# A ViT tower on eight cores: middle taps of three depthwise branches on ScalarE, two mixed taps on VectorE, the gate on GpSimd, the embedding reordered

## The chip, the cores and the metric

The kernel runs on all 8 cores of one Trainium2 chip, each with its own 4 of 32 images and its own copy of the weights. No core talks to another. The time is that of the slowest core, in microseconds of the device.

## The reference, cut to what matters

The program is a patch embedding with two branches, a fusion, one attention layer and a mixture of experts. The change lies in the first two lines; `192` channels, a 7x7 grid, 4 images on a core:

```python
loc = conv(x, pl_w, pl_b, stride=16);  loc = dwconv(gelu(loc), pl_dw, pl_pw, pl_pwb)
g = gelu(conv(wavelet_packet(x), pg_w1, pg_b1));  g = gelu(dwconv(g, pg_dw, pg_pw, pg_pwb))
glob = conv(g, pg_w2, pg_b2);  gate = 0.5 * (tanh(alpha) + 1.0)
h = (1.0 - gate) * loc + gate * glob
h = relu(dwconv(h, f1...));  h = relu(dwconv(h, f2...));  h = dwconv(loc + h, f3...)
# dwconv: a depthwise 3x3 with padding 1, then a pointwise 192x192 with a bias
# behind it: layer norm, class tokens, attention, layer norm, experts
```

## The kernel before, in words

Everything is fp32 and written by hand, engine by engine: each engine runs its own list in order, and semaphores (`wait_ge`, `then_inc`) are the only order between them. There is no planner.

Channels lie on partitions. 192 channels are 128 ("A") and 64 ("P"), so each branch has a tile of its first 128 channels, GG for the global branch and GL for the local one, and the two remaining 64 share the mixed tile GM: loc on partitions 0 to 63, g on 64 to 127. A tile has 196 columns (49 places x 4 images) in two halves of 98, each followed by a line of 14 zeros, so that a shift over both halves is one access pattern of 15 lines of 14 columns.

**Embedding (TensorE, L390 to L428).** Six pieces of 128 pixels (k) are summed in PSUM. For each c of three, `embed_g(c)` is two matmuls of 128 columns, `embed_mixed(c)` four of 64 weight columns, which go in pairs into the lower and the upper half of a bank, `embed_loc(c)` two of 128. Each matmul is two records in the trace, and a pair of 64-column ones runs side by side. The weights of loc come by DMA in three parts (`plw`, L352), and `embed_mixed(c)` waits for part c. ScalarE makes GG, GM and GL from the three sums with GELU (`embedded`, L722 to L734), in this order as emb_done reaches 1, 2, 3.

**Depthwise taps.** A depthwise 3x3 has a middle tap and eight side taps (`SHIFTS`, L77). For GG and GL all run on VectorE (`depthwise_a`, L864 to L878): the middle tap writes dst (TG or TL), the side taps are added in turn to odd (OG or OL, zeroed by GpSimd) and dst, so that each waits only for the one before the last, and a sum ends it. For GM the eight side taps are matmuls against diagonal matrices DG made by GpSimd (`depthwise` on TensorE, L430), and VectorE adds the middle tap to their sum and writes TM (`middle_tap_to`, L857), at the place `between = 4` within the taps of GL.

**Order of TensorE behind the embedding.** Depthwise of GM (L465), `g_from_a` on TG (L468), `both_from_b` on TM (L471), `from_a` w2 on G2A (L498), `loc_from_a` on TL (L500), `from_p` w2 on G2P (L502). ScalarE makes G2A and G2P (L737) from the g sums, LMA and LMP from the loc sums with the gate as scale and bias (L742; it waits for gate_step 5 at L739), then LOCA and LOCP. VectorE makes CURA and CURP (L917, L921), the input of the three layers.

**The gate.** ScalarE computes tanh(alpha) into TH (L731). VectorE makes the factors from it in five steps of 128x2, each waiting for the one before, between the taps of GG and those of GL (L904 to L908).

**GpSimd** clears tiles and makes the diagonals; after the ones in KV (L1156) it waits for all branch taps (L1159) and makes the diagonals of layers 2 and 3.

The semaphore `tap` counts VectorE's taps: 10 for a branch (middle, eight, sum); TensorE, GpSimd and the later layers wait for multiples of it.

Of the kernel before, what the change touches and what calls it, by code (L numbers as in the profile page):

```python
# [16 lines left out]
G = IMG // PATCH  # L17
# [63 lines left out]
def vit_tower(nc, x, plw, w1k, had, pww, vec, bcw, cst, wqk, wout, mw1, mw2, a1, a1b, a2, gw, b2r, out_main, out_cls):  # L81
    ctx = ExitStack()
    with ctx:
        def sb(name, cols, parts=128):
            return ctx.enter_context(nc.sbuf_tensor(name, [parts, cols], F32))

        def sem(name):
            return ctx.enter_context(nc.semaphore(name))
# [23 lines left out]


        GL, GM, GG = (sb(n, 2 * (CP + LINE)) for n in ("GL", "GM", "GG"))
        TL, TG, OL, OG = (sb(n, 2 * (CP + LINE)) for n in ("TL", "TG", "OL", "OG"))
        TM = sb("TM", CA)
        G2A, G2P = sb("G2A", CA), sb("G2P", CP)
        LOCA, LOCP, LMA, LMP = sb("LOCA", CA), sb("LOCP", CP), sb("LMA", CA), sb("LMP", CP)
# [49 lines left out]
        sd_ready, haar_done, we_ready = sem("sd_ready"), sem("haar_done"), sem("we_ready")  # L168
        emb_done, gelu_ready, dwm_done, tm_ready = sem("emb_done"), sem("gelu_ready"), sem("dwm_done"), sem("tm_ready")
        tap = sem("tap")  # L170
        tanh_done, gate_step = sem("tanh_done"), sem("gate_step")
        g_done, g2_ready, w2_done, loc_done, lm_ready, loc_ready = (
            sem(n) for n in ("g_done", "g2_ready", "w2_done", "loc_done", "lm_ready", "loc_ready"))
# [74 lines left out]
        def windows(ap, dy, dx, inp):  # L248

            y0, x0 = (max(0, dy), max(0, dx)) if inp else (max(0, -dy), max(0, -dx))  # L250
            ny, nx = G - (0 if (dy, dx) == SHIFTS[0] else abs(dy)), G - abs(dx)
            return ap.rearrange("p (h y x) -> p h y x", h=2, x=LINE)[:, :, y0:y0 + ny, x0 * NP:(x0 + nx) * NP]
# [85 lines left out]

        branch_taps = 9 + 1
        p_taps = 9 + 1
        layer_taps = [2 * branch_taps + p_taps * (l + 1) for l in range(3)]

# [31 lines left out]
        def _(pe):  # L376
            def mm(out, lhsT, rhs, start, stop):
                return nc.tensor.matmul(out, lhsT, rhs, start=start, stop=stop)  # L378
# [22 lines left out]
            def embed_mixed(c):  # L401
                pe.wait_ge(ld_plw[c], 16)
                for k in (2 * c, 2 * c + 1):
                    embed(1, slice(0, DB), loc_columns(k, DA, D), k)
                    last = embed(1, slice(DB, 2 * DB), g_columns(k, 0, DB), k)
                return last

            def embed_loc(c):
                for k in (2 * c, 2 * c + 1):
                    last = embed(2, slice(0, DA), loc_columns(k, 0, DA), k)  # L410
                return last
# [9 lines left out]
            embed_g(1)  # L421
            embed_g(2).then_inc(emb_done, 1)
            embed_mixed(0)
            embed_loc(0)
            embed_mixed(1)
            embed_loc(1)
            embed_mixed(2).then_inc(emb_done, 1)
            embed_loc(2).then_inc(emb_done, 1)  # L428

            def depthwise(acc, src, f, done):  # L430

                for j, (dy, dx) in enumerate(SHIFTS):
                    last = mm(windows(acc, dy, dx, False), DG[:, f, j, :], windows(src, dy, dx, True), j == 0, j == NSH - 1)
                last.then_inc(done, 1)


# [25 lines left out]
            pe.wait_ge(dg_ready, 1)  # L462
            pe.wait_ge(lines_ready, 6)
            pe.wait_ge(gelu_ready, 2)
            depthwise(PSUM[:, DWM_BANK, 0:CA], GM[:, :], 0, dwm_done)  # L465
            pe.wait_ge(ld_pw[0], 16)
            pe.wait_ge(tap, branch_taps)
            g_from_a()  # L468
# [248 lines left out]
        def _(act):  # L717
# [11 lines left out]
            act.wait_ge(ld_vec, 16)  # L729
            a0 = VEC["alpha_A"][0]  # L730
            nc.scalar.activation(TH[:, 0:2], V[:, a0:a0 + 2], ACT.Tanh).then_inc(tanh_done, 1)  # L731
            embedded(0, GG, "bias_g")
            embedded(1, GM, "bias_mixed")
            embedded(2, GL, "bias_loc")  # L734
            for j, (dst, n, bias) in enumerate(((G2A, CA, "pgb_A"), (G2P, CP, "pgb_P"))):
                act.wait_ge(g_done, j + 1)
                nc.scalar.activation(dst[:, :], PSUM[:, G_BANKS[j], 0:n], ACT.Gelu, bias=v(bias)).then_inc(g2_ready, 1)  # L737
# [104 lines left out]
        def _(dve):  # L842
# [11 lines left out]
            def middle_tap(acc, src, f):  # L854
                nc.vector.tensor_scalar(acc, src, v(f), None, ALU.mult).then_inc(tap, 1)

            def middle_tap_to(dst, acc, src, f, done, made):  # L857

                dve.wait_ge(done, 1)
                nc.vector.scalar_tensor_tensor(out=dst, in0=padded(src), scalar=v(f), in1=in_halves(acc),  # L860
                                               op0=ALU.mult, op1=ALU.add).then_inc(made, 1)


            def depthwise_a(src, dst, odd, f, before, between):  # L864

                rows = slice(0, (2 * G + 1) * LINE)
                middle_tap(dst[:, rows], src[:, rows], f)
                for j, (dy, dx) in enumerate(SHIFTS):
                    if j == between:
                        middle_tap_to(in_halves(TM[:, :]), PSUM[:, DWM_BANK, 0:CA], GM[:, :], "dw_mixed", dwm_done, tm_ready)  # L870
                    if j > 0:
                        dve.wait_ge(tap, before + j)
                    acc = (odd, dst)[j % 2]
                    out = rows_between(acc, dy, dx, False)
                    nc.vector.scalar_tensor_tensor(out=out, in0=rows_between(src, dy, dx, True), scalar=v(f, 1 + j), in1=out,
                                                   op0=ALU.mult, op1=ALU.add).then_inc(tap, 1)
                dve.wait_ge(tap, before + 9)
                nc.vector.tensor_tensor(dst[:, rows], dst[:, rows], odd[:, rows], ALU.add).then_inc(tap, 1)  # L878

            def depthwise_p(src, dst, odd, f, before):  # L880
# [8 lines left out]

            dve.wait_ge(lines_ready, 8)  # L890
            dve.wait_ge(gelu_ready, 1)
            depthwise_a(GG[:, :], TG[:, :], OG[:, :], "dw_g", 0, None)

            steps = [0]

            def step(ins):
                steps[0] += 1
                ins.then_inc(gate_step, 1)
                dve.wait_ge(gate_step, steps[0])

            dve.wait_ge(tanh_done, 1)
            dve.wait_ge(ld_vec, 16)
            p0, q0 = VEC["plb_A"][0], VEC["b2_A"][0]
            step(nc.vector.tensor_scalar(TH[:, 2:4], TH[:, 0:2], 1.0, 0.5, ALU.add, ALU.mult))  # L904
            step(nc.vector.tensor_scalar(TH[:, 4:6], TH[:, 2:4], -1.0, 1.0, ALU.mult, ALU.add))
            step(nc.vector.tensor_tensor(TH[:, 6:8], TH[:, 2:4], V[:, q0:q0 + 2], ALU.mult))
            step(nc.vector.tensor_tensor(TH[:, 0:2], TH[:, 4:6], V[:, p0:p0 + 2], ALU.mult))
            step(nc.vector.tensor_tensor(TH[:, 8:10], TH[:, 0:2], TH[:, 6:8], ALU.add))  # L908


            dve.wait_ge(gelu_ready, 3)
            depthwise_a(GL[:, :], TL[:, :], OL[:, :], "dw_loc", branch_taps, 4)


            dve.wait_ge(w2_done, 1)
# [206 lines left out]
        @block.gpsimd  # L1122
        def _(gp):
            for ap in (GM, GG, GL, *CURA):
                gp.memset(zero_lines(ap[:, :]), 0.0).then_inc(lines_ready, 1)
            for ap in (OG, OL):
                gp.memset(ap[:, :], 0.0).then_inc(lines_ready, 1)
            gp.memset(EPSC[:, :], EPS)
            for h in range(2):
                gp.memset(TAPA[2][:, TR * h + CP:TR * (h + 1)], 0.0)  # L1130
            gp.memset(TAPP[2][:, CP:], 0.0)
            for l in range(3):
                gp.memset(ODD[l][:, :], 0.0)
# [164 lines left out]
```

## Time and profile before

| | us |
|---|---|
| median of 3 runs | 80.13 (79.86 to 80.42) |
| the profiled execution, its time | 80.08 |
| its span on the slowest core (core 4) | 78.3 |
| spans of the eight cores | 77.6 to 78.3 |
| PE busy | 70.2 (90%) |
| VectorE (DVE) busy | 39.6 (51%) |
| ScalarE (ACT) busy | 26.7 (34%) |
| GpSimd (POOL) busy | 10.9 (14%) |

The time is the whole execution, the span runs from the first to the last instruction on a core; 1.8 us lie around it. Busy shares are averages over the whole span. The chain of waits goes back from the last instruction to whatever released each step; "issue" in it is time in which an engine waited for nothing that the profile shows. The number beside PE in a time line counts records, two for each matmul in fp32; a few may be missing.

### The profile page before, as it was taken

The page shows a single profiled execution, that of the slowest core. Times are in us where ns is not written, and L with a number is a line of the kernel's source. Part 1 is how long each engine was busy: PE and PEld are TensorE (multiplying, and loading weights), DVE is VectorE, ACT ScalarE, POOL GpSimd, SP SyncE. Part 2 cuts the span into 40 slices and gives each one's busy share as a digit, 9 for nine tenths or more (in the row PEclk, how much of TensorE's full clock was granted, in tenths as well). Part 3 has the DMA queues.
Part 4 walks back from the last instruction along what each step waited for, and adds up shares of the span by engine and source line. Part 5 has one row for each costly group of instructions (what it writes and reads, how often), then busy time and mean ns, then how long its engine had stood idle before and what let it go on. Part 6 is the DMA issues. An engine that isn't in the chain of part 4 may idle for free.

```text
span 78.3 us, 1446 instructions; the slowest of 8 cores (77.6 to 78.3 us)
## 1 busy us (share of the span) xinstructions
PE 70.2 (90%) x546; PEld 52.4 (67%) x546; DVE 39.6 (51%) x155; ACT 26.7 (34%) x64; POOL 10.9 (14%) x36
## 2 busy tenths in 40 slices
PE   3999879999998989998996999898988999999950
PEld 3855557769567769886984855686457953898710
DVE  1033112976927939296885389844754740432030
ACT  1602222022225044200238564968137894200000
POOL 6619075000050050000000000000410000000000
PEclk9999999999999999999999999999999999999998
DMA  0999899999999999789999600000000000001100
GB/s 12 242 155 224 247 283 327 348 274 239 309 173 244 235 204 220 192 202 236 452 420 376 224 24 0 4 0 0 8 0 0 0 0 0 8 0 50 50 0 9
DMA packets 3772, 11.73 MB, mean 150 GB/s; under 512 B 669, under 2 KB 2709, under 8 KB 3541
## 3 DMA queue, kind: packets, MB, share of 16 engines
q1 hardware_dynamic: 3478, 11.53, 54.5%
q10 hardware_dynamic: 288, 0.12, 0.5%
q8 instruction: 4, 0.07, 0.3%
q14 instruction: 2, 0.02, 0.1%
HBM read 11.44 MB, written 0.22 MB: 149 GB/s over the span
## 4 chain that ended last, share of the span: by engine, by line
PE 58%; DVE 17%; DMA 9%; ACT 9%; issue 3%; SPq 2%; DVEq 0%; ACTq 0%
PE PSUM L378 53%; DMA W1K<-w1k 9%; DVE ODD L851 2%; DVE TAPP L851 2%; DVE ST L943 2%; ACT P L785 2%; ACT L767 2%; PE PSUM L675 1%; DVE MX L1016 1%; PE PSUM L575 1%; SPq L350 1%; SPq L349 1%; DVE P L1019 1%; ACT KV L794 1%; PE PSUM L590 1%
## 5 line engine op out<-in xcount | busy, mean ns | idle before, releaser
L378 PE MATMUL PSUM<-WARM 128*128 128x256 f32 x40 | 11.6, 437 | 1.3 <-DVE WARM L843 1.3
L378 PEld LDWEIGHTS PSUM<-WARM 128*128 128x128 f32 x40 | 8.6, 222 | 3.4 <-DVE WARM L843 1.3
L378 PE MATMUL PSUM<-CURA,DG 128*128 128x144 f32 (+2 forms) x48 | 7.2, 303 | 0.6 <-ACT CURA L755 0.3
L378 PE MATMUL PSUM<-X,WE 128*128 128x196 f32 (+1 forms) x48 | 7.6, 343 | 0.0
L378 PEld LDWEIGHTS PSUM<-CURA,DG 128*128 128x128 f32 x48 | 6.7, 189 | 1.1 <-issue 0.9
L378 PEld LDWEIGHTS PSUM<-X,WE 128*128 128x128 f32 (+1 forms) x48 | 5.4, 162 | 2.3 <-issue 1.8
L1139 POOL TENSOR_SCALAR_AFFINE_SELECT DG<-V 128x1024 f32<-128x1024 f32 x4 | 4.4, 1091 | 18.1 <-DVE TL L878 9.1
L848 DVE TENSOR_TENSOR SD<-W1K 128x192 f32<-128x192 f32 x6 | 1.9, 354 | 7.1 <-DMA W1K<-w1k 7.1
L1166 POOL TENSOR_TENSOR H2B<-H,BC 128x192 f32<-128x192 f32 x2 | 1.2, 588 | 27.4 <-DVE H L1035 27.4
L378 PE MATMUL PSUM<-X2T,MW 96*128 96x180 f32 x24 | 4.2, 321 | 0.5 <-ACT X2T L828 0.5
L761 ACT ACTIVATE DEV<-MV,EPSC 128x1 f32<-128x1 f32 x6 | 1.6, 290 | 8.8 <-DVE MV L947 8.8
L378 PE MATMUL PSUM<-MW,HIDT 128*128 128x192 f32 x24 | 4.2, 326 | 0.0
L378 PEld LDWEIGHTS PSUM<-X2T,MW 96*128 96x128 f32 x24 | 3.6, 188 | 0.8 <-issue 0.8
L378 PE MATMUL PSUM<-SD,HAD 128*128 128x384 f32 x6 | 3.3, 633 | 0.9 <-DVE SD L848 0.8
L378 PEld LDWEIGHTS PSUM<-MW,HIDT 128*128 128x128 f32 x24 | 3.9, 190 | 0.0
L728 ACT ACTIVATE WE<-PSUM 128x384 f32<-128x384 f32 x3 | 1.5, 491 | 6.9 <-PE PSUM L378 6.9
L378 PE MATMUL PSUM<-A,TOK 97*32 97x384 f32 (+3 forms) x48 | 3.7, 436 | 0.0
L851 DVE SCALAR_TENSOR_TENSOR ODD<-CURP,V,ODD 128x84 f32<-128x84 f32 (+1 forms) x12 | 3.5, 295 | 0.0
L851 DVE SCALAR_TENSOR_TENSOR TAPP<-CURP,V,TAPP 128x72 f32<-128x72 f32 (+1 forms) x12 | 3.5, 289 | 0.0
L378 PE MATMUL PSUM<-A,HX 128*32 128x192 f32 x60 | 3.1, 328 | 0.0
L378 PE MATMUL PSUM<-XT,WQK 96*128 96x204 f32 x12 | 2.3, 342 | 0.6 <-ACT XT L771 0.6
L1007 DVE TENSOR_SCALAR BD<-KT,CST 128x204 f32<-128x204 f32 (+1 forms) x8 | 2.0, 316 | 1.7 <-ACT KT L775 1.7
(165 smaller groups left out, 117.4 us busy)
## 6 DMA issues: line engine op xcount, KB each, us to landing
A<-a SPq DMA_DIRECT2D x2, 2880.0 KB, 32.0
MW<-mw SPq DMA_DIRECT2D x2, 576.0 KB, 18.5
PW<-pww SPq DMA_DIRECT2D x2, 448.0 KB, 8.5
X<-x SPq DMA_DIRECT2D x3, 196.0 KB, 5.6
W1K<-w1k SPq DMA_DIRECT2D x3, 192.0 KB, 5.0
WE<-plw SPq DMA_DIRECT2D x3, 192.0 KB, 7.7
BC<-bcw SPq DMA_DIRECT2D x1, 384.0 KB, 9.7
WQK<-wqk SPq DMA_DIRECT2D x1, 288.0 KB, 10.2
```

The source lines that it names most:

```text
L349: sp.dma_start(W1K[:, c, :, :], w1k[:, c, :, :]).then_inc(ld_w1[c], 16)
L378: return nc.tensor.matmul(out, lhsT, rhs, start=start, stop=stop)
L728: nc.scalar.activation(g_weights(c), PSUM[:, HAAR_BANK[c], 0:2 * D], ACT.Copy).then_inc(we_ready, 1)
L761: nc.scalar.activation(DEV[:, NU * i + u:NU * i + u + 1], MV[:, (NU * i + u) * 2 + 1:(NU * i + u + 1) * 2], ACT.Sqrt, bias=EPSC[:, :]).the ...
L767: nc.scalar.activation(DEV[:, 3 * NU + 2:3 * NU + 3], EPSC[:, :], ACT.Exp)
L785: nc.scalar.activation(at, at, ACT.Exp, scale=SCALE).then_inc(p_ready, 1)
L848: nc.vector.tensor_tensor(SD[:, c, m, :], W1K[:, c, 0, :], W1K[:, c, 1, :], op).then_inc(sd_ready, 1)
L851: nc.vector.scalar_tensor_tensor(out=out, in0=window(src, dy, dx, True), scalar=v(f, 1 + SHIFTS.index((dy, dx))), in1=out, op0=ALU.mult, o ...
L943: nc.vector.bn_stats(ST[:, (NU * i + u) * 6:(NU * i + u + 1) * 6], src).then_inc(stats[i], 1)
L1007: nc.vector.tensor_scalar(BD[0:parts, h, k, :, :], KT2[0:parts, k, :, 0, 0:S], CST[0:parts, C_HEAD + h:C_HEAD + h + 1], None, ALU.mult).th ...
L1139: gp.affine_select(DG[:, k, :, :], w, [[0, NSH], [-1, 128]], ALU.is_equal, 0.0, base=0, channel_multiplier=1).then_inc(dg_ready, 1)
L1166: gp.tensor_tensor(H2B[:, tile_rows(u)], H2[:, tile_rows(u)], MB2, ALU.add).then_inc(h2b_ready, 1)
```

## The change

1. The embedding runs g, then all three mixed parts, then all three loc parts.
2. The middle taps of GG, GM and GL are made by ScalarE: a Copy with the tap as scale, over 210 columns, right behind each GELU, into TG, OM (a new tile) and TL. It waits for its own GELU. VectorE's branch starts with side tap 0 (into odd) and waits for the copy ahead of side tap 1 (into dst). A branch counts 9 taps.
3. TensorE does six of the eight side taps of GM; the last two, (1, -1) and (1, 1), are added by VectorE to OM between the two branches, the second waiting for the first. `mixed_sum` adds OM to TensorE's sum and writes TM, at the same place as `middle_tap_to` before.
4. The five gate steps move from VectorE to GpSimd, behind the ones in KV and ahead of its wait for the taps. VectorE waits for gate_step 5 ahead of CURA.

```diff
-        branch_taps = 9 + 1
+        branch_taps = 8 + 1
+        mixed_on_pe = NSH - 2
...
             embed_mixed(0)
+            embed_mixed(1)
+            embed_mixed(2).then_inc(emb_done, 1)
             embed_loc(0)
-            embed_mixed(1)
             embed_loc(1)
-            embed_mixed(2).then_inc(emb_done, 1)
             embed_loc(2).then_inc(emb_done, 1)
...
-            depthwise(PSUM[:, DWM_BANK, 0:CA], GM[:, :], 0, dwm_done)
+            depthwise(PSUM[:, DWM_BANK, 0:CA], GM[:, :], 0, dwm_done, mixed_on_pe)
...
-            embedded(0, GG, "bias_g")
-            embedded(1, GM, "bias_mixed")
-            embedded(2, GL, "bias_loc")
+            act.wait_ge(lines_ready, 3)
+            for j, (src, dst, bias, f) in enumerate(((GG, TG, "bias_g", "dw_g"), (GM, OM, "bias_mixed", "dw_mixed"),
+                                                     (GL, TL, "bias_loc", "dw_loc"))):
+                embedded(j, src, bias)
+                act.wait_ge(gelu_ready, j + 1)
+                nc.scalar.activation(dst[:, 0:ROW_COLS], src[:, 0:ROW_COLS], ACT.Copy, scale=v(f)).then_inc(mid_ready, 1)
...
+            def line_tap(acc, src, f, j):
+                dy, dx = SHIFTS[j]
+                out = rows_between(acc, dy, dx, False)
+                return nc.vector.scalar_tensor_tensor(out=out, in0=rows_between(src, dy, dx, True), scalar=v(f, 1 + j), in1=out,
+                                                      op0=ALU.mult, op1=ALU.add)
+
+            def mixed_sum():
+
+                dve.wait_ge(dwm_done, 1)
+                dve.wait_ge(mixed_tap, NSH - mixed_on_pe)
+                nc.vector.tensor_tensor(in_halves(TM[:, :]), in_halves(PSUM[:, DWM_BANK, 0:CA]), padded(OM[:, :]), ALU.add).then_inc(tm_ready, 1)
...
-            def depthwise_a(src, dst, odd, f, before, between):
-
-                rows = slice(0, (2 * G + 1) * LINE)
-                middle_tap(dst[:, rows], src[:, rows], f)
-                for j, (dy, dx) in enumerate(SHIFTS):
+            def depthwise_a(src, dst, odd, f, before, middle, between):
+
+                for j in range(NSH):
                     if j == between:
-                        middle_tap_to(in_halves(TM[:, :]), PSUM[:, DWM_BANK, 0:CA], GM[:, :], "dw_mixed", dwm_done, tm_ready)
-                    if j > 0:
-                        dve.wait_ge(tap, before + j)
...
+                        mixed_sum()
+                    if j == 1:
+                        dve.wait_ge(mid_ready, middle)
+                    if j > 1:
+                        dve.wait_ge(tap, before + j - 1)
+                    line_tap((odd, dst)[j % 2], src, f, j).then_inc(tap, 1)
+                dve.wait_ge(tap, before + NSH)
...
-            depthwise_a(GG[:, :], TG[:, :], OG[:, :], "dw_g", 0, None)
...
+            depthwise_a(GG[:, :], TG[:, :], OG[:, :], "dw_g", 0, 1, None)
+
+            dve.wait_ge(mid_ready, 2)
+            for n, j in enumerate(range(mixed_on_pe, NSH)):
+                if n > 0:
+                    dve.wait_ge(mixed_tap, n)
+                line_tap(OM[:, :], GM[:, :], "dw_mixed", j).then_inc(mixed_tap, 1)
 
             dve.wait_ge(gelu_ready, 3)
-            depthwise_a(GL[:, :], TL[:, :], OL[:, :], "dw_loc", branch_taps, 4)
+            depthwise_a(GL[:, :], TL[:, :], OL[:, :], "dw_loc", branch_taps, 3, 4)
+
+
+            dve.wait_ge(gate_step, 5)
...
+            gp.wait_ge(tanh_done, 1)
+            p0, q0 = VEC["plb_A"][0], VEC["b2_A"][0]
+            step(gp.tensor_scalar(TH[:, 2:4], TH[:, 0:2], 1.0, 0.5, ALU.add, ALU.mult))
+            step(gp.tensor_scalar(TH[:, 4:6], TH[:, 2:4], -1.0, 1.0, ALU.mult, ALU.add))
+            step(gp.tensor_tensor(TH[:, 6:8], TH[:, 2:4], V[:, q0:q0 + 2], ALU.mult))
+            step(gp.tensor_tensor(TH[:, 0:2], TH[:, 4:6], V[:, p0:p0 + 2], ALU.mult))
+            step(gp.tensor_tensor(TH[:, 8:10], TH[:, 0:2], TH[:, 6:8], ALU.add))
+
             gp.wait_ge(tap, 2 * branch_taps)
```

## Rows read from the trace of the kernel before

**Rows 1.** The page: the chain that ended last, by engine.

```profile
PE 58%; DVE 17%; DMA 9%; ACT 9%; issue 3%; SPq 2%; DVEq 0%; ACTq 0%
```

**Rows 2.** Chain of waits in order of time: start, us, what.

```profile
11.80 9.28 PE PSUM L378 x65
...
21.59 2.66 PE PSUM L378 x20
```

**Rows 3.** PE in windows of 0.1 us: start, us from first to last, records.

```profile
12.85 0.50 PE L378 MATMUL PSUM<-X,WE 128*64 128x196 f32 x4
13.71 0.49 PE L378 MATMUL PSUM<-X,WE 128*128 128x196 f32 x2
```

**Rows 4.** Windows by block: length; PE, PEld, DVE, ACT, POOL busy; PEclk, DMA.

```profile
12.63:13.44 0.81, 0.81 (x9) 0.48 (x8) 0.17 (x1) 0.42 (x1) 0.29 (x3) 1.00 1.01 370
13.44:14.30 0.86, 0.86 (x6) 0.63 (x4) 0.86 (x4) 0.00 (x0) 0.00 (x0) 1.00 1.03 368
...
16.79:17.56 0.77, 0.77 (x6) 0.74 (x5) 0.51 (x4) 0.42 (x1) 0.00 (x0) 1.00 1.01 224
```

**Rows 5.** PE in order of time, behind the embedding.

```profile
19.24 0.41 PE L378 MATMUL PSUM<-GM,DG 128*128 128x144 f32 x2
...
19.73 0.81 PE L378 MATMUL PSUM<-TG,PW 128*128 128x196 f32 x6
20.50 0.93 PE L378 MATMUL PSUM<-TM,PW 64*128 64x196 f32 x12
...
22.52 0.92 PE L378 MATMUL PSUM<-TL,PW 128*128 128x196 f32 x6
```

**Rows 6.** ScalarE: timeline, then groups by form (count, busy, mean ns).

```profile
16.91 0.42 ACT L724 ACTIVATE GM<-PSUM,V 128x196 f32<-128x196 f32 x1 [3.75 <-PE PSUM L378]
17.76 0.43 ACT L724 ACTIVATE GL<-PSUM,V 128x196 f32<-128x196 f32 x1 [0.43 <-PE PSUM L378]
...
23.22 0.51 ACT L742 ACTIVATE LMA<-PSUM,TH 128x196 f32<-128x196 f32 x1 [1.40 <-PE PSUM L378]
...
L785 ACT ACTIVATE P<-P 128x204 f32<-128x204 f32 x2 | 0.7, 374 | 1.0 <-DVE P L1019 0.9
...
L745 ACT ACTIVATE LOCA<-PSUM,V 128x196 f32<-128x196 f32 x1 | 0.4, 421 | 0.0
```

**Rows 7.** VectorE: timeline, last a group of the later stage.

```profile
13.27 0.33 DVE L855 TENSOR_SCALAR TG<-GG,V 128x210 f32<-128x210 f32 x1 [3.12 <-ACT GG L724]
...
16.45 0.16 DVE L904 TENSOR_SCALAR TH<-TH 128x2 f32<-128x2 f32 x1
...
18.30 0.33 DVE L855 TENSOR_SCALAR TL<-GL,V 128x210 f32<-128x210 f32 x1 [0.90 <-ACT GL L724]
18.54 0.42 DVE L875 SCALAR_TENSOR_TENSOR OL<-GL,V,OL 128x196 f32<-128x196 f32 x1
18.87 0.39 DVE L875 SCALAR_TENSOR_TENSOR TL<-GL,V,TL 128x168 f32<-128x168 f32 x1
...
19.93 0.42 DVE L860 SCALAR_TENSOR_TENSOR TM<-GM,V,PSUM 128x196 f32<-128x196 f32 x1
...
21.62 0.38 DVE L878 TENSOR_TENSOR TL<-TL,OL 128x210 f32<-128x210 f32 x1
...
L1035 DVE TENSOR_TENSOR H<-PSUM,H 128x192 f32<-128x192 f32 x2 | 0.7, 342 | 1.2 <-PE PSUM L378 1.2
```

**Rows 8.** Loads: issue of plw, its time to landing, and that of A.

```profile
L352 SPq DMA_DIRECT2D WE<-plw x3: 432/432/1360, 3.6 to 4.6; - x3
...
DMA to landing us min/median/max: 7.4/7.7/8.4
...
A<-a SPq DMA_DIRECT2D x2, 2880.0 KB, 32.0
```

**Rows 9.** GpSimd: the two last memsets, and the group of H2B.

```profile
12.64 0.33 POOL L1156 MEMSET KV<- 64x24 f32 x2
...
L1166 POOL TENSOR_TENSOR H2B<-H,BC 128x192 f32<-128x192 f32 x2 | 1.2, 588 | 27.4 <-DVE H L1035 27.4
```

More of the change, by code:

```diff
@@ L40 @@
 CT = 32
+ROW_COLS = (2 * G + 1) * LINE
 NQ = 128 // CT
@@ L114, in vit_tower @@
         GL, GM, GG = (sb(n, 2 * (CP + LINE)) for n in ("GL", "GM", "GG"))
-        TL, TG, OL, OG = (sb(n, 2 * (CP + LINE)) for n in ("TL", "TG", "OL", "OG"))
+        TL, TG, OL, OG, OM = (sb(n, 2 * (CP + LINE)) for n in ("TL", "TG", "OL", "OG", "OM"))
         TM = sb("TM", CA)
@@ L170, in vit_tower @@
         tap = sem("tap")
+        mid_ready, mixed_tap = sem("mid_ready"), sem("mixed_tap")
         tanh_done, gate_step = sem("tanh_done"), sem("gate_step")
@@ L423, in _, with depthwise @@
             embed_mixed(0)
+            embed_mixed(1)
+            embed_mixed(2).then_inc(emb_done, 1)
             embed_loc(0)
-            embed_mixed(1)
             embed_loc(1)
-            embed_mixed(2).then_inc(emb_done, 1)
             embed_loc(2).then_inc(emb_done, 1)
-            def depthwise(acc, src, f, done):
-                for j, (dy, dx) in enumerate(SHIFTS):
-                    last = mm(windows(acc, dy, dx, False), DG[:, f, j, :], windows(src, dy, dx, True), j == 0, j == NSH - 1)
+            def depthwise(acc, src, f, done, n=NSH):
+                for j, (dy, dx) in enumerate(SHIFTS[:n]):
+                    last = mm(windows(acc, dy, dx, False), DG[:, f, j, :], windows(src, dy, dx, True), j == 0, j == n - 1)
                 last.then_inc(done, 1)
@@ L861, in middle_tap_to @@
                                                op0=ALU.mult, op1=ALU.add).then_inc(made, 1)
-            def depthwise_a(src, dst, odd, f, before, between):
-                rows = slice(0, (2 * G + 1) * LINE)
-                middle_tap(dst[:, rows], src[:, rows], f)
-                for j, (dy, dx) in enumerate(SHIFTS):
+            def depthwise_a(src, dst, odd, f, before, middle, between):
+                for j in range(NSH):
                     if j == between:
-                        middle_tap_to(in_halves(TM[:, :]), PSUM[:, DWM_BANK, 0:CA], GM[:, :], "dw_mixed", dwm_done, tm_ready)
-                    if j > 0:
-                        dve.wait_ge(tap, before + j)
[L873 to L877, printed above, removed]
+                        mixed_sum()
[5 more added lines that the diff above has]
+                dve.wait_ge(tap, before + NSH)
+                rows = slice(0, ROW_COLS)
                 nc.vector.tensor_tensor(dst[:, rows], dst[:, rows], odd[:, rows], ALU.add).then_inc(tap, 1)
@@ L891, in _ @@
             dve.wait_ge(gelu_ready, 1)
-            depthwise_a(GG[:, :], TG[:, :], OG[:, :], "dw_g", 0, None)
[L894 to L908, printed above, removed]
+            depthwise_a(GG[:, :], TG[:, :], OG[:, :], "dw_g", 0, 1, None)
[4 more added lines that the diff above has]
+                line_tap(OM[:, :], GM[:, :], "dw_mixed", j).then_inc(mixed_tap, 1)
             dve.wait_ge(gelu_ready, 3)
-            depthwise_a(GL[:, :], TL[:, :], OL[:, :], "dw_loc", branch_taps, 4)
+            depthwise_a(GL[:, :], TL[:, :], OL[:, :], "dw_loc", branch_taps, 3, 4)
+            dve.wait_ge(gate_step, 5)
             dve.wait_ge(w2_done, 1)
@@ L1158, in _, with step @@
             gp.sem_inc(pads, 1)
+            steps = [0]
+            def step(ins):
+                steps[0] += 1
+                ins.then_inc(gate_step, 1)
+                gp.wait_ge(gate_step, steps[0])
+            gp.wait_ge(tanh_done, 1)
[5 more added lines that the diff above has]
+            step(gp.tensor_tensor(TH[:, 8:10], TH[:, 0:2], TH[:, 6:8], ALU.add))
             gp.wait_ge(tap, 2 * branch_taps)
```

## The prediction

> **What bounds the kernel now.** I read the page first: PE is busy for 90% of a span of 78.3 us, and the chain of waits gives PE 58% of it and VectorE 17% [rows 1]. The chain in order of time then shows that from 11.80 to 21.08 us it is PE alone, 65 matmul records in a row; with one GELU between them another 2.66 us of PE follow from 21.59 [rows 2]. So the stretch that the change touches lies wholly on the path that sets the end, and PE's own order and count decide it, not VectorE.
>
> The PE timeline shows why that stretch is long. Inside a block the records follow each other at 0.16 us: two starts lie within 0.49 us where one lasts 0.33 (two pairs within 0.50 for the 64-column ones, which run in pairs) [rows 3]. Four such steps are 0.66 us. But a block of embed_mixed (12.63 to 13.44) takes 0.81 us, and one of embed_loc between two mixed ones (13.44 to 14.30) takes 0.86 [rows 4]. Each passage between 64-column and 128-column matmuls costs extra, 0.15 + 0.20 = 0.35 us for a mixed and a loc block together. The last loc block, which is followed by 128-column work, takes 0.77. I call T the start of both_from_b, the first matmul on TM: 20.50 us now [rows 5]. Everything behind it (G2A, w2, CURA, the three layers) follows by semaphores and not by time.
>
> VectorE and ScalarE: GL's GELU ends at 17.76 + 0.43 = 18.19; VectorE then runs the middle tap at 18.30, side taps at 18.54, 18.87, 19.18 and 19.51, TM's step at 19.93 (0.42) and TL's sum at 21.62 [rows 6, 7]. TM ends at 20.35 and PE takes it 0.15 us later. PE shows no idle time between g_from_a (19.73 to 20.50, 0.77) and T either [rows 5], so at T both were level: whoever shortens only one of them gains next to nothing.
>
> **The change part by part.**
>
> Order of the embeddings. Mixed, loc, mixed, loc, mixed, loc becomes three mixed, three loc. Two of the three mixed-loc pairs of passages vanish: 2 x 0.35 = 0.70 us (0.69 with unrounded starts). Three mixed blocks end at 12.63 + 3 x 0.81 - 2 x 0.15 = 14.76, three loc blocks at 14.76 + 0.86 + 0.86 + 0.77 - 2 x 0.20 = 16.85; with unrounded starts 16.87 instead of 17.56. Bounds: 0, if the passages cost nothing that another place does not pay, and 0.70; the rows repeat three times, so I take 0.69. GM's GELU started 0.12 us after the end of its block, so it comes at 14.89 (16.91 now), GL's at 17.76 - 0.69 = 17.07. The third mixed block needs plw part 2 at 14.0: it was issued by 4.6 and lands 7.4 to 8.4 us later, at 13.0 [rows 8]. One microsecond is left; costs nothing.
>
> Depthwise of the mixed tile on PE. Two of eight taps go, the last four of 16 records; the first of the four starts at 19.24, 1.68 after the block's start [rows 5]. It starts at 16.87 (GM has been ready since 15.32), so g_from_a follows at 18.55, and with its 0.77 PE is free for T at 19.32.
>
> Middle taps. VectorE loses a TENSOR_SCALAR of 0.33 us (0.245 of its queue) from each branch. ScalarE gains three copies of 128x210. No copy with a scale from a tile from SBUF is in the trace. Nearest from below: P<-P, 128x204 from SBUF, 0.37; from above: LMA with scale and bias both from tiles, 0.51, against LOCA with one such operand, 0.42 [rows 6]. So 0.37 + 0.01 + 0.09 = 0.47. GG, GM and GL are written by the instruction just ahead, so each copy waits for it, 0.04 us. ScalarE: 13.20 to 13.67, 15.36 to 15.83, 17.53 to 18.00; what is queued behind each is the next GELU, which is due 1.2 us later or more, and after the third G2A at 20.1. Free for ScalarE.
>
> The Trainium skill, "ScalarE: Activation LUTs", section "Rules for kernel authors", says to put a multiply on VectorE and not on ScalarE. Were it kept there, the tap would start at 17.60 and side tap 1 at 18.18, 0.58 behind it as now [rows 7], so T would be 0.14 later than by the copy: the row speaks for the move, though only by as much. By the same page's figures (186 ns, 93 for each pointer operand, 0.833 per element) the copy is an estimated 0.45 us, which would leave the sum as it is.
>
> VectorE, branch g. It has the pattern of branch loc from a middle tap at 13.27 on, 0.10 behind the end of GG's GELU [rows 7]. Side tap 0 takes that place; tap 1, at 13.27 + 0.58 = 13.85 now, comes when the copy is in, 13.71. All behind it is 0.14 earlier and the queue free at 16.31, where the first gate step stood at 16.45. PE wants TG at 18.55. Free.
>
> Gate operations. Five steps from 16.45 to 17.40 leave VectorE [rows 7]. On GpSimd they stand between the two KV memsets (12.64 to 12.97) and the wait for the taps. Their price there is not shown; 0.14 (one memset of 64x24) to 0.59 (H2B, 128x192) each [rows 9], taken as 0.2 as two columns are nearest the memset: done by about 14.1, at 0.65 with waits by 16.3. LMA (23.22 now, 22.2 then) needs them; the diagonal behind them waits for TL's sum at 21 anyway. Free.
>
> Two mixed taps on VectorE. The first needs OM (15.83) and the queue (16.31): 16.31, 0.39 long as such a tap of 168 columns; the second waits for it, 0.03 as the gate steps do (16.45 + 0.16, next 16.65): 16.73, queue free 0.30 later, at 17.03. GL comes at 17.53. Hidden with 0.50 us to spare; without the cover it would cost 0.72.
>
> Branch loc and TM. Tap 0 at 17.53, tap 1 when the copy is in: 18.04; taps 2 and 3 at 18.35 and 18.68 (the spacings 0.31, 0.33, 0.30 of rows 7), the sum into TM at 18.98. PE's dwm_done comes about 0.2 behind the end of its block (TM's step at 19.93, block to 19.73), at 18.75, and is no longer what TM waits for. mixed_sum is a TENSOR_TENSOR with one PSUM operand, 0.34 for 192 columns [rows 7], so 0.35 where 0.42 stood. With the 0.15 of today's handing over, T = 18.98 + 0.35 + 0.15 = 19.48. VectorE, not PE (19.32), is then the later one, through GL, its copy and three taps.
>
> **Sum.** T moves from 20.50 to 19.48: 1.02 us. Behind it: w2 from G2A begins 1.09 after T [rows 2], loc_from_a (22.52 now) 0.93 later, at 21.50 [rows 5]. TL's sum came 1.69 after TM's step, now 1.65 as that step is shorter: 18.98 + 1.65 + 0.38 = 21.01, in time by half a microsecond; it is what is late next. CURA and all behind follow with the same shift. Loads: the last two of A land at about 14.5 + 32 = 47 us [rows 8], and experts run from 59; none comes onto the path. Gain 1.0 us against the profiled execution's 80.08 (its span 78.3 and 1.8 around it), 0.05 under the median of 80.13: 79.1 us. Bounds of this case: the copy between 0.37 and 0.51 moves T by -0.10 or +0.04, the handing over by 0.1, PE's bound is another -0.16 at most, and the three runs lie within 0.3 of their median: 78.8 to 79.4.
>
> **Rivals.**
>
> (a) GpSimd's steps hold VectorE. From 13.05 on, the side taps of g, each with two tensor inputs in SBUF, run beside five GpSimd operations that read SBUF. No row shows such a pair: GpSimd does nothing between its KV memsets and the end of the branches. Up to 0.50 us of hold is hidden by VectorE's pause before GL; at 5 x 0.2 = 1.0 us T comes 0.5 later: 79.6. The Trainium skill, "SBUF — State Buffer", section "Who interferes with whom", says that a VectorE instruction with two SBUF inputs and a GpSimd one that reads SBUF exclude each other for the whole instruction; by it this case holds. Chance 0.13.
>
> (b) The same hold with H2B's length, 5 x 0.59 = 2.95 us: minus 0.50 hidden, T is 2.45 later than forecast, gain -1.4: 81.5. It decides from a hold of 1.5 us on (0.50 + 1.02). Against it: H2B has 192 columns and two inputs, these have two columns. Chance 0.05.
>
> (c) The passages are not saved, because the blocks were long for another reason (weights, the wait on a load). Then GL comes at 17.76, T at 20.17: gain 0.33, 79.75. Against it: the 0.81 and 0.86 repeat, and no wait stands in them. Chance 0.08.
>
> (d) T moves, the end does not: a later stretch waits for something fixed in time that the trace does not show, or PE's granted clock, 1.00 in every stretch here [rows 4], falls somewhere. 80.1. Chance 0.12.
>
> **How the numbers follow.** Forecast 0.62, (a) 0.13, (b) 0.05, (c) 0.08, (d) 0.12. What a measurement can tell from no change is 1%, 79.33 and below for faster, 80.93 for slower. The forecast gives 0.55 to faster and 0.07 to the same, (a) 0.04 to faster, (c) and (d) the same, (b) slower, with 0.01 from (d): faster 0.59, same 0.35, slower 0.06. The range takes the forecast, (a) and (c): 78.8 to 79.9.
>
> **What would show it.** Right: mixed matmuls in one run of 12 steps from 12.6 to 14.8, the depthwise from 16.9, TM's sum near 19.0, both_from_b near 19.5 with PE idle about 0.2 us before it, TL in time, later stretches unchanged in length. Wrong: gaps inside the mixed run; taps of g longer than 0.39 to 0.42 between 13 and 15 us, or their spacings; a copy over 0.55; the chain going over VectorE by TL instead of by TM; a gate step after 22.

## The result, and the profile after

The kernel after takes 0.987 of the time of the one before (95% interval 0.9824 to 0.9916), 1.04 us of 80.1; the median of its six runs is 79.74 us (78.82 to 81.95), beside 80.23 for six of the kernel before. The ratio leaves out the disturbed runs of both, in which some cores are late or at a lower clock, and the medians do not. Further runs of both, on another chip, had medians of 80.53 (8 runs) against 81.41 (11).

In the profiled execution, 80.25 us, two cores are late before the changed stretch is reached. On core 2 VectorE's last pair of additions on W1K starts at 10.57 us (9.07 on core 4). On core 7 TensorE's matmuls take nearly twice as long until about 11 us. I therefore read core 4, the one shown of before. The spans and granted clocks by core of after, then two of the matmuls that keep TensorE busy, on core 7 and, below, on core 4:

```profile
core 2: 78.4 us, clock 0.997
...
core 4: 76.9 us, clock 0.995
core 5: 76.8 us, clock 1.000
...
core 7: 78.5 us, clock 1.000
...
9.99 1.00 PE L381 MATMUL PSUM<-WARM 128*128 128x256 f32 x2
```

```profile
7.86 0.59 PE L381 MATMUL PSUM<-WARM 128*128 128x256 f32 x2
```

The page is of core 7, so its totals carry that delay (PE 70.6 us busy, before 70.2) and can't be used for the gain.

TensorE on core 4, by windows and then in order of time (windows: length, PE busy, PEclk, DMA share, GB/s):

```profile
12.17:14.30 2.13, 2.13 (x25) 1.00 1.05 319
14.30:16.40 2.10, 2.10 (x14) 1.00 1.02 320
...
16.40 1.84 PE L381 MATMUL PSUM<-GM,DG 128*128 128x196 f32 x12
18.08 0.81 PE L381 MATMUL PSUM<-TG,PW 128*128 128x196 f32 x6
19.02 0.93 PE L381 MATMUL PSUM<-TM,PW 64*128 64x196 f32 x12
...
21.03 0.92 PE L381 MATMUL PSUM<-TL,PW 128*128 128x196 f32 x6
```

The three mixed blocks take 2.13 us and the three loc blocks 2.10, together 4.23, where the six blocks of [rows 4] took 4.93. The depthwise has 12 records.

ScalarE on core 4:

```profile
12.34 0.42 ACT L727 ACTIVATE GG<-PSUM,V 128x196 f32<-128x196 f32 x1 [1.05 <-PE PSUM L381]
...
14.43 0.42 ACT L727 ACTIVATE GM<-PSUM,V 128x196 f32<-128x196 f32 x1 [1.16 <-PE PSUM L381]
14.88 0.47 ACT L740 ACTIVATE OM<-GM,V 128x210 f32<-128x210 f32 x1
16.60 0.43 ACT L727 ACTIVATE GL<-PSUM,V 128x196 f32<-128x196 f32 x1 [1.25 <-PE PSUM L381]
17.06 0.47 ACT L740 ACTIVATE TL<-GL,V 128x210 f32<-128x210 f32 x1
```

VectorE on core 4:

```profile
15.91 0.82 DVE L866 SCALAR_TENSOR_TENSOR OM<-GM,V,OM 128x168 f32<-128x168 f32 x2
17.07 0.42 DVE L866 SCALAR_TENSOR_TENSOR OL<-GL,V,OL 128x196 f32<-128x196 f32 x1 [0.34 <-ACT GL L727]
17.57 0.39 DVE L866 SCALAR_TENSOR_TENSOR TL<-GL,V,TL 128x168 f32<-128x168 f32 x1
...
18.52 0.35 DVE L873 TENSOR_TENSOR TM<-PSUM,OM 128x196 f32<-128x196 f32 x1
...
20.14 0.38 DVE L894 TENSOR_TENSOR TL<-TL,OL 128x210 f32<-128x210 f32 x1
...
22.45 0.42 DVE L925 SCALAR_TENSOR_TENSOR CURA<-PSUM,TH,LMA 128x196 f32<-128x196 f32 x1 [1.93 <-PE PSUM L381]
```

Cores differ in when their loads come, so I measure from the start of GG's GELU. Of before, core 4, that row and the one of CURA are:

```profile
12.74 0.42 ACT L724 ACTIVATE GG<-PSUM,V 128x196 f32<-128x196 f32 x1 [0.99 <-PE PSUM L378]
...
23.88 0.42 DVE L917 SCALAR_TENSOR_TENSOR CURA<-PSUM,TH,LMA 128x196 f32<-128x196 f32 x1 [1.88 <-PE PSUM L378]
```

D, from there to the first matmul on TM, is 20.50 - 12.74 = 7.76 before [rows 5] and 19.02 - 12.34 = 6.68 after, and within 0.01 the same on all eight cores of both. CURA comes 11.14 and 10.11 behind GG's GELU. The chain of waits of core 4 shows the new release: before, 65 records in a row and then G2A's GELU [rows 2]; now

```profile
11.34 7.56 PE PSUM L381 x58
18.89 0.12 issue
19.02 0.58 PE PSUM L381 x3
19.60 0.02 issue
19.62 0.43 ACT G2A L743
```

PE runs out at 18.89 and stands for 0.12 us until VectorE's sum into TM (18.52 + 0.35) is handed over.

### The profile page after: what moved, and what is told of

Read it like the earlier page. It is cut to its first block, busy times and chain, and to the rows that moved or that the text cites. A ratio compares the mean times of both kernels' runs of the same rounds, so it can differ in the third digit from the quotient of the medians.

```text
span 78.5 us, 1442 instructions; the slowest of 8 cores (76.7 to 78.5 us)
## 1 busy us (share of the span) xinstructions
PE 70.6 (90%) x542; PEld 53.5 (68%) x542; DVE 39.1 (50%) x150; ACT 28.1 (36%) x67; POOL 11.9 (15%) x41
## 4 chain that ended last, share of the span: by engine, by line
PE 63%; DVE 17%; ACT 9%; DMA 5%; issue 3%; DVEq 0%; ACTq 0%
PE PSUM L381 59%; DMA W1K<-w1k 5%; DVE ODD L857 2%; DVE TAPP L857 2%; DVE ST L951 2%; ACT P L791 2%; ACT L773 2%; PE PSUM L678 1%; DVE MX L1024 1%; PE PSUM L578 1%; DVE P L1027 1%; ACT KV L800 1%; PE PSUM L593 1%; DVE SD L854 1%; DVE H L1043 1%
## 5 line engine op out<-in xcount | busy, mean ns | idle before, releaser
L381 PE MATMUL PSUM<-WARM 128*128 128x256 f32 x40 | 12.9, 474 | 1.2 <-DVE WARM L849 1.2
L381 PEld LDWEIGHTS PSUM<-WARM 128*128 128x128 f32 x40 | 9.3, 240 | 4.0 <-issue 1.5
L381 PE MATMUL PSUM<-X,WE 128*128 128x196 f32 (+1 forms) x48 | 6.9, 335 | 0.0
L381 PE MATMUL PSUM<-SD,HAD 128*128 128x384 f32 x6 | 3.9, 749 | 0.6 <-DVE SD L854 0.6
L866 DVE SCALAR_TENSOR_TENSOR OG<-GG,V,OG 128x196 f32<-128x196 f32 (+2 forms) x4 | 1.6, 406 | 4.5 <-ACT GG L727 4.5
```

Of the source, the lines that this page charges most:

```text
L866: return nc.vector.scalar_tensor_tensor(out=out, in0=rows_between(src, dy, dx, True), scalar=v(f, 1 + j), in1=out, op0=ALU.mult, op1=ALU.add)
```

## The experiments

Each table row is from the trace of a core at full granted clock in that stretch; "time" is the ratio to the kernel before with its interval, where it was timed.

| kernel | D | CURA | time |
|---|---|---|---|
| before | 7.76 | 11.14 | 1 |
| the order alone | 7.06 | 10.45 | 0.995 (0.990 to 1.000) |
| after, old order | 7.58 | 11.02 | 0.991 (0.986 to 0.996) |
| after, eight taps on TensorE | 6.97 | 10.44 | 0.998 (0.994 to 1.003) |
| after, gate on VectorE | 7.06 | 10.50 | 0.990 (0.981 to 0.998) |
| after, middle taps of GG and GL on VectorE | 6.75 | 10.18 | |
| after | 6.68 | 10.11 | 0.987 (0.982 to 0.992) |
| after, sum into TM one tap earlier | 6.48 | 9.95 | 0.981 (0.978 to 0.985) |
| after, three mixed taps, sum two taps earlier | 6.20 | 9.78 | 0.988 (0.983 to 0.993) |
| before, passages doubled | 9.13 | 12.52 | |

The runs came on four chips. On that of the first four experiments, four to six of eight cores were granted 0.81 of the clock from 15 or 16 us on, most of them for 5 to 6 us, and two cores of experiment 1 for about 15. Their ratios are blurred by it, so I go by the distances of the trace.

**1. The order of the embedding alone.**

```diff
 (the kernel before)
             embed_mixed(0)
+            embed_mixed(1)
+            embed_mixed(2).then_inc(emb_done, 1)
             embed_loc(0)
-            embed_mixed(1)
             embed_loc(1)
-            embed_mixed(2).then_inc(emb_done, 1)
             embed_loc(2).then_inc(emb_done, 1)
```

> The kernel before with the new order of the embedding alone (three mixed blocks, then three loc blocks). Measure D: from the start of GG's GELU to T, the first matmul on TM; 7.76 us before and 6.68 after on every core. If two passages between 64-column and 128-column matmuls cost 0.35 us each, D falls by 0.69 to 7.07, since VectorE and PE move together, and the time by 0.7 us (ratio 0.991). If the blocks are long for another reason, D stays at 7.76 and the ratio is 1.00.

D is 7.06 and CURA 10.45. The order alone gives 0.69 to 0.70 us; rival (c) falls. Core 6:

```profile
11.54 0.42 ACT L724 ACTIVATE GG<-PSUM,V 128x196 f32<-128x196 f32 x1 [0.99 <-PE PSUM L378]
...
18.60 0.93 PE L378 MATMUL PSUM<-TM,PW 64*128 64x196 f32 x12
```

Two other reasons for the long blocks can be looked at. A passage also changes the bank of PSUM, and `embed_mixed` waits for a part of plw. The bank costs nothing: from the last loc matmul to the first of the depthwise it changes too, at equal width, and of the kernel before, core 4, the rows are

```profile
17.23 0.49 PE L378 MATMUL PSUM<-X,WE 128*128 128x196 f32 x2
17.56 0.62 PE L378 MATMUL PSUM<-GM,DG 128*128 128x196 f32 x3
```

The second record of the first row starts at 17.23 + 0.49 - 0.33 = 17.39, and 17.56 is 0.17 behind it, a step as within a block. The waits cost nothing either: they still stand between the three mixed blocks of after, which take 2.13 us, three times 0.66 and one passage of 0.15.

**2. The other parts with the old order.** The diff of 1, backwards, in the kernel after.

> The kernel after with the old order of the embedding. If the parts simply add, D is 6.68 + 0.69 = 7.37 and 0.4 us of the gain stays. By VectorE's queue it is less: GM's GELU comes 4.17 behind GG's, OM's copy ends at 5.10, the two mixed taps hold the queue until 5.86, past GL's GELU (5.45), so the taps of GL start late and T comes at 7.64: only 0.1 us of the gain is left (ratio to before 0.998). The order is then what gives the two mixed taps their cover.

D 7.58, CURA 11.02: 0.12 us is left at CURA of the 0.34 that adding would leave (1.03 - 0.69). VectorE of core 6, where GG's GELU starts at 12.34:

```profile
17.41 0.82 DVE L866 SCALAR_TENSOR_TENSOR OM<-GM,V,OM 128x168 f32<-128x168 f32 x2 [1.42 <-ACT OM L740]
18.14 0.41 DVE L866 SCALAR_TENSOR_TENSOR OL<-GL,V,OL 128x196 f32<-128x196 f32 x1
```

It idles 1.42 us for OM, and then the mixed taps stand in front of GL, whose GELU had ended at 17.73. With GM 2.17 us ahead of GL the two taps lie in a pause; with 0.85 they don't. The measured ratio, 0.991, is better than the trace's 0.998. On its four cores at the lower clock CURA comes 0.30 to 0.48 us later than on the others, where the kernel before loses 0.81 to 1.06 (experiment 10, on another chip); that would lower the ratio, but is not shown to be the reason.

**3. Eight side taps on TensorE.**

```diff
 (the kernel after)
-        mixed_on_pe = NSH - 2
+        mixed_on_pe = NSH
...
-                dve.wait_ge(mixed_tap, NSH - mixed_on_pe)
```

> The kernel after with all eight side taps of the mixed tile on TensorE again. PE then binds T: the depthwise starts 4.06 behind GG's GELU and lasts 2.17, g_from_a 0.77, so D is 7.00, 0.32 more than after (ratio to before 0.991). If VectorE alone set T, as the forecast has it for six taps, and PE had room, D would stay at 6.68; if the two taps were of no use at all the time would be that of after, 0.987.

D 6.97: PE binds, and the two taps moved give 0.29 us. The ratio, 0.998, is 0.7% worse than 0.991 expected, which its interval leaves out. On the four cores of the die at 0.81, D was 7.67 to 7.72 and CURA 0.8 us later than on the others; but the kernel before loses as much at CURA there (0.81 to 1.06), so the lower clock does not explain it. Why the time does not follow the trace stays open.

**4. The gate on VectorE.** The five steps stand again between GG's taps and the mixed ones, on VectorE.

> The kernel after with the five gate steps on VectorE again, between the taps of GG and the two mixed ones. They take 0.97 us of a pause that is 0.35 to 0.45 long, so the taps of GL start 0.56 later; 0.18 of that lies beside the copy of the middle tap, which they wait for anyway: D 7.06, 0.38 more than after. If the pause were to hide all of it, D stays at 6.68; if none, 7.65.

D 7.06 to 7.07. The gate's move is worth 0.38 us here, as its 0.97 us no longer fits in a pause of 0.34.

**5. The middle taps of GG and GL on VectorE.**

```diff
 (the kernel after)
+                if j == 1:
                     act.wait_ge(gelu_ready, j + 1)
                     nc.scalar.activation(dst[:, 0:ROW_COLS], src[:, 0:ROW_COLS], ACT.Copy, scale=v(f)).then_inc(mid_ready, 1)
...
+                nc.vector.tensor_scalar(dst[:, 0:ROW_COLS], src[:, 0:ROW_COLS], v(f), None, ALU.mult).then_inc(vmid, 1)
                 for j in range(NSH):
```

> The kernel after with the middle taps of GG and GL on VectorE again; ScalarE keeps the copy for the mixed tile. D (GG's GELU to the first matmul on TM) is 6.68 after. GL's GELU ends 4.69 behind GG's; the middle tap would start at 4.79 and the first tap that needs it 0.58 later, at 5.37 instead of 5.23: D 6.82. If a ScalarE copy of 0.47 us were a loss against VectorE's 0.33, D would fall below 6.68; if VectorE's queue has no room for two more operations, it is above 7.0.

D 6.75: the copies on ScalarE give 0.07 us, half of the 0.14 expected. Core 4, where GL's GELU starts at 16.08 and ends at 16.51:

```profile
16.54 0.33 DVE L885 TENSOR_SCALAR TL<-GL,V 128x210 f32<-128x210 f32 x1 [0.19 <-ACT GL L727]
16.79 0.42 DVE L867 SCALAR_TENSOR_TENSOR OL<-GL,V,OL 128x196 f32<-128x196 f32 x1
```

The tap starts 0.03 behind the GELU and not 0.10 as before. In the kernel before that instruction carried two waits (the GELU, and the last gate step); with one, 0.07 is gone. So half of what the copies seemed to give comes from taking the gate steps out of the way. Experiment 3 shows the same: there the waits for OM and for the GELU stand together ahead of GL's first operation, and it starts 0.10 behind the GELU, where after, with one wait, has 0.03.

**6. The passages doubled, in the kernel before.**

```diff
-            embed_mixed(0)
-            embed_loc(0)
...
+            for c in range(CIN):
+                for i in range(2):
+                    last = embed_mixed_part(c, i)
...
+                    last = embed_loc(c, (i,))
```

`embed_mixed_part(c, i)` is the pairs of 64-column matmuls of k = 2c + i alone, `embed_loc(c, (i,))` the 128-column matmul of the same k.

> The kernel before, mixed and loc matmuls changing places after every k, six mixed and six loc blocks where there were three of each; no more matmuls than before. If each pair of passages costs 0.35 us, the start of the depthwise goes from 4.82 to 5.86 behind GG's GELU and D from 7.76 to 8.80. If the blocks were long for another reason, the depthwise stays at 4.82.

GL's GELU comes 6.07 us behind GG's (18.62 - 12.55) instead of 5.02: the passages cost 1.05 for three more pairs, 0.35 each. D is 9.13, 0.33 more than expected. Of this 0.26 is the depthwise, which starts at 6.12 and not 5.86, as it waited for GM: GM's GELU comes at 5.55 with one loc block of two records left behind it, and ends at 5.98. The other 0.07 is lost within the depthwise. ScalarE's rows:

```profile
12.55 0.42 ACT L731 ACTIVATE GG<-PSUM,V 128x196 f32<-128x196 f32 x1 [0.99 <-PE PSUM L378]
18.11 0.42 ACT L731 ACTIVATE GM<-PSUM,V 128x196 f32<-128x196 f32 x1 [5.13 <-PE PSUM L378]
18.62 0.43 ACT L731 ACTIVATE GL<-PSUM,V 128x196 f32<-128x196 f32 x1
```

The Trainium skill, "TensorEngine Tiling (Array Packing)", section "Key Properties", says of a change of tiling mode that it drains the TensorE. The rows agree in that a passage costs time, 0.35 us a pair for these fp32 matmuls of 196 columns; they do not show the drain itself.

**7. Three mixed taps on VectorE, the sum two taps earlier.**

```diff
 (the kernel after)
-        mixed_on_pe = NSH - 2
+        mixed_on_pe = NSH - 3
...
-            depthwise_a(GL[:, :], TL[:, :], OL[:, :], "dw_loc", branch_taps, 3, 4)
+            depthwise_a(GL[:, :], TL[:, :], OL[:, :], "dw_loc", branch_taps, 3, 2)
```

> The kernel after with three mixed taps on VectorE, five on TensorE, and the sum into TM ahead of GL's side tap 2 instead of 4. PE is free for T at 4.06 + 1.40 + 0.77 = 6.22, VectorE has TM in time (5.66 + 0.5), so D is 6.22 instead of 6.68. But TL then ends 8.31 behind GG's GELU and loc_from_a, due 2.01 behind T, at 8.23, waits 0.1 to 0.2: CURA comes at 9.83 instead of 10.11. Ratio to before 0.984. If VectorE's queue is full already, CURA stays at 10.11 or comes later.

D 6.20, CURA 9.78: 0.33 us ahead of after by the trace. The ratio is no better than after's, 0.988. In its profile three of eight cores come 0.1 to 0.7 us late to GG's GELU (3.38 to 3.94 behind VectorE's last pair of additions, elsewhere 3.27; two cores each of before, of after and of experiment 8 do too, so it is hardly of this kernel). The profile does not say why, and why the time does not follow the trace stays open.

**8. The sum into TM one tap earlier.** The last argument of that call is 3 instead of 4, and nothing else.

> The kernel after with the sum into TM ahead of GL's side tap 3 instead of 4. If VectorE is what T waits for, as forecast, T moves up until PE itself is the later one, at 4.06 + 1.68 + 0.77 = 6.51: D 6.51, CURA 9.94. If PE was the later one already, D stays at 6.68.

D 6.48, CURA 9.95. That T moved by 0.20 for moving one instruction of VectorE shows that VectorE and not PE was the later one. The time is 0.981 of before (0.978 to 0.985), median 78.79 us. By the trace it is 0.16 us, 0.2%, ahead of after and 0.17 us behind experiment 7. That its ratio is the lowest of all is not explained by this; the interval overlaps with after's.

**9. Large additions on GpSimd.**

```diff
 (the kernel after)
+            gp.wait_ge(warm, 1)
+            for i in range(5):
+                gp.tensor_tensor(H2B[:, tile_rows(i % 2)], WARM[:, 0:D], WARM[:, 0:D], ALU.add).then_inc(scr, 1)
+                gp.wait_ge(scr, i + 1)
             gp.wait_ge(tanh_done, 1)
```

> The kernel after with five additions of 128x192 on GpSimd (into H2B, not yet in use) ahead of the gate steps, so that they run beside the taps of GG; each took 0.59 alone. In the profile of after, the gate steps that ran beside VectorE's taps took 0.23 to 0.38 us instead of 0.19, and the taps kept their lengths: if GpSimd is always the one that gives way, D stays at 6.68 and the five additions are longer. If whoever starts first holds the other for its whole instruction (rival b), a tap behind an addition is late by up to 0.59, the branch by up to 3 us, and D is up to 9.3.

GpSimd and VectorE, core 6:

```profile
12.11 2.84 POOL L1177 TENSOR_TENSOR H2B<-WARM 128x192 f32<-128x192 f32 x5 [0.18 <-POOL KV L1164]
...
12.76 0.63 DVE L866 SCALAR_TENSOR_TENSOR TG<-GG,V,TG 128x168 f32<-128x168 f32 x1
13.31 0.69 DVE L866 SCALAR_TENSOR_TENSOR OG<-GG,V,OG 128x196 f32<-128x196 f32 x1
...
15.07 0.39 DVE L866 SCALAR_TENSOR_TENSOR TG<-GG,V,TG 128x180 f32<-128x180 f32 x1
```

Five taps of GG take 0.54 to 0.69 us instead of 0.39 to 0.42; once the additions are over, they are short again. From the first tap to the branch's sum it is 3.82 us (12.29 to 16.11), without the additions 2.72 (12.59 to 15.31, experiment 10): VectorE is held for 1.1 us. GpSimd isn't. The five additions as a group, core 6 (busy us, mean ns of one):

```profile
L1177 POOL TENSOR_TENSOR H2B<-WARM 128x192 f32<-128x192 f32 x5 | 2.5, 505 | 0.5 <-POOL KV L1164 0.2
```

On core 1, where the first addition (11.99 to 12.50) is over before the first tap starts (12.88), it takes 0.51 us too. So the hold of rivals (a) and (b) exists, but is 1.1 us and not 2.95 for operations of this size, and VectorE alone bears it. In the kernel after it is the other way about. Its gate steps on core 4, beside the taps, against core 7, where the taps had not begun:

```profile
13.01 0.35 POOL L1178 TENSOR_SCALAR TH<-TH 128x2 f32<-128x2 f32 x1
13.44 0.31 POOL L1179 TENSOR_TENSOR TH<-TH,V 128x2 f32<-128x2 f32 x1
```

```profile
13.32 0.19 POOL L1178 TENSOR_SCALAR TH<-TH 128x2 f32<-128x2 f32 x1
13.59 0.19 POOL L1179 TENSOR_TENSOR TH<-TH,V 128x2 f32<-128x2 f32 x1
```

The taps beside them keep their 0.39 to 0.42.

On this chip PE was at 0.81 in the stretch and so later itself, and D was 7.01 to 7.18 with the additions and 6.98 to 7.17 without. Still T waits for VectorE. Core 6, PE and, below, VectorE's sum into TM:

```profile
17.90 0.94 PE L381 MATMUL PSUM<-TG,PW 128*128 128x196 f32 x6
18.91 1.06 PE L381 MATMUL PSUM<-TM,PW 64*128 64x196 f32 x12
```

```profile
18.42 0.35 DVE L873 TENSOR_TENSOR TM<-PSUM,OM 128x196 f32<-128x196 f32 x1
```

T starts 0.14 behind the end of the sum, as in after at full clock, and 1.01 behind the start of g_from_a, where without the additions it is 0.87 on every core. So it is on seven of eight cores, by 0.02 to 0.19 us; only on core 1, where the taps start 0.9 us behind the additions (core 6: 0.2), PE is the later one. The sum comes 6.67 behind GG's GELU (18.42 - 11.75). In after at full clock that was 6.18, and VectorE's queue is full from that GELU to the sum, so it does not go by PE's clock: at full clock the additions would have made T later by an estimated 0.49 us. At the lower clock PE hides most of this, and the time shows none of it (80.46 to 80.49 us, after 79.97 to 80.91).

**10. Both kernels on one chip, again.**

> The kernel before, unchanged, for its trace on the chip of the other runs of this call: D 7.76 and CURA 11.14 behind GG's GELU on every core, as in its first profile. If those depended on the chip, they differ.

> The kernel after, unchanged, for a ratio with more runs behind it: 0.987 by the trace (1.03 us at CURA, 0.05 won behind it, 0.06 lost at GG's GELU, of 80.1). If that gain were given back elsewhere, the ratio is above 0.99.

On the two cores at full clock before has D 7.76 and CURA 11.15, as on the first chip. On the other six it has 8.2 to 8.6, on the eight of after 6.98 to 7.17. Stretches of before and of after, core 4, PE by windows:

```profile
14.00:16.00 2.00, 2.00 (x18) 1.00 1.03 329
16.00:18.00 2.00, 2.00 (x12) 0.82 1.00 226
18.00:20.00 2.00, 2.00 (x14) 0.81 1.11 246
```

```profile
14.00:16.00 2.00, 2.00 (x13) 0.88 1.02 335
16.00:18.00 2.00, 2.00 (x14) 0.81 1.04 231
18.00:20.00 2.00, 1.86 (x20) 0.81 1.30 294
```

Both kernels meet the lower clock, on this chip, at nearly the same place, and core 6's CURA is 12.04 before and 10.79 after. The medians are 81.41 and 80.53, a ratio of 0.989. As most cores of most of these runs have the lower clock somewhere, it supports the gain and does not measure it again.

**11. Three mixed taps, and one wait less at GG's GELU.**

```diff
 (the kernel of experiment 7)
+            act.wait_ge(lines_ready, 3)
             act.wait_ge(ld_vec, 16)
             a0 = VEC["alpha_A"][0]
             nc.scalar.activation(TH[:, 0:2], V[:, a0:a0 + 2], ACT.Tanh).then_inc(tanh_done, 1)
-            act.wait_ge(lines_ready, 3)
```

> The kernel with three mixed taps on VectorE and the sum ahead of side tap 2, and ScalarE's wait for the cleared lines moved ahead of tanh, so that GG's GELU waits for its matmul alone. The last additions in front of TensorE's third Haar matmul to GG's GELU take 3.27 us in after and 3.21 before: 3.21 again if the second wait is what costs it, 3.27 if not. CURA 9.78. The span is 0.4 us under that of after and the ratio to before 0.982.

VectorE's last pair of additions to GG's GELU: 3.21 us or 3.20 on six of eight cores, where the shortest of after is 3.27. The second wait in front of GG's GELU costs 0.06 us. CURA came at 10.49 to 10.78 at the lower clock (after 10.79 to 11.01), so 9.78 could not be checked. Ratio 0.986 (0.976 to 0.996): the interval holds 0.982 and after's 0.987 alike.

## Why the prediction was right

It said 79.1 us, a gain of 1.0, with 59% for faster by over 1%; measured are 0.987, or 1.04 us. The interval of the ratio, 0.7 to 1.4 us, is wide beside the forecast's own bounds, and the median of 79.74 lies 0.6 above the forecast, though inside its range. So that the ratio comes out at the forecast gain to the second digit is in part luck. What shows the mechanism is the trace: T was to move by 1.02 us, and by the distances it moved by 1.08 less 0.06, as said below.

- **The passages.** 0.69 forecast; 0.70 by the windows (4.93 to 4.23), 0.69 by experiment 1, and 0.35 a pair again in experiment 6. This is two thirds of the gain.
- **The copy.** 0.47 forecast from two rows of other shapes, 0.47 measured. Its wait for the GELU was 0.04, and 0.03 to 0.04 in the trace (16.60 + 0.43, then 17.06).
- **The two mixed taps in VectorE's pause.** From 3.57 behind GG's GELU on, forecast and measured; GL's first tap finds the queue free. The timeline's pause of 0.34 counts from the end of the second tap (16.73), the forecast's 0.50 from the place where the queue would take the next, some 0.1 earlier.
- **T.** VectorE later than PE: confirmed by experiment 8, by 0.20 us where the forecast had 0.16. 19.48 forecast for core 4 with GG at 12.74, so D 6.74; measured 6.68.
- **TL in time, and everything behind it.** TL's sum starts 1.62 behind TM's (the forecast's 1.65 took off 0.04 where its own step is 0.07 shorter), ends at 20.52 and loc_from_a starts at 21.03; the distance from CURA to PE's last record is 52.18 us after and 52.23 before.

Smaller steps missed. The gate on GpSimd, put at five steps of 0.2 us, took 1.65 us on core 4 (12.73 to 14.38), which costs nothing as nobody waits for it until LMA. Nothing was put down for the extra wait for the cleared lines ahead of GG's GELU: it delays that GELU by 0.06 us on every core (experiment 11). As GM and GL do not move with it, D is shorter by the same 0.06 and the sum still stands. CURA itself lost 0.05 (1.03 against D's 1.08), which is regained by CURP, the one that the chain follows.

The forecast for keeping the middle taps on VectorE, 0.14, was twice the measured 0.07. The reason given for it, the 0.10 between GELU and tap, was for the most part (0.07) the cost of a second wait and not of the handing over.

Rival (a) named the right pair and the wrong loser: beside operations of two columns it is GpSimd that waits. Its price was sound: it had T 0.5 us later for a hold of 1.0, and experiment 9, with a hold of 1.1, gives an estimated 0.49. Rival (b)'s hold of 2.95 us was 1.1 even with additions of 128x192. Rival (d) has this much to it, that on two of the chips a stretch from about 15 us on has a granted clock of 0.81; but both kernels have it.

What the prediction did not ask is how the parts depend on each other. The order alone gives 0.69 at CURA, the rest alone 0.12, both 1.03: 0.22 us come from the order making the room in which the rest works.

## What to carry to other kernels

Where full and half-width matmuls alternate, count the passages in the timeline, not only the matmuls: here they were 0.35 us a pair, and sorting the blocks by shape cost nothing. Work that an engine takes over is hidden only if the order of the producers leaves that engine a pause; ask for each move what the queue holds at that moment. And when one engine stands only a little for another, move the one instruction that hands over, before moving work: that gave another 0.16 us at CURA.

## What the runs showed of the hardware

- ScalarE: a Copy of 128x210 from SBUF with a scale from a tile takes 0.47 us.
- An instruction with a second semaphore wait started 0.06 to 0.07 us later than with one (GG's GELU on ScalarE, experiment 11; GL's first operation on VectorE, experiments 3 and 5).
- GpSimd: an operation on 128x2 takes 0.19 us, and 0.27 to 0.28 from start to start if each waits for the one before; beside VectorE's taps with two tensor inputs in SBUF it took up to 0.38. The Trainium skill, "SBUF — State Buffer", section "Who interferes with whom", has such a pair contend for a port that is an exclusive lock. The traces agree that one side waits: GpSimd with 128x2, VectorE with 128x192. They don't show one engine standing for the whole instruction of the other: the five additions, 2.5 us, and five taps, 1.68 us without them (12.59 to 14.27, experiment 10, core 6), lay together within 3.0 us (12.11 to 15.15).
- On two of the chips the granted clock of PE was 0.81 from 15 to 17 us on, with PE busy throughout from 12 us on, on most or half of the cores, for 5 to 7 us on some of them and about 15 us on others. On one of these chips both kernels were traced, and both have it. It lies between the two levels of 1.2 and 2.4 GHz.
